# Two of three stored weight sums streamed, the third made on VectorE; residual adds moved to VectorE; down blocks in swapped buffers

## The diff under test

S3 is no longer made by GpSimd in tile 1 and stored; two sums per group are stored and streamed (512 KB in place of 768 KB). In tiles 2 to 8 VectorE makes S3 = A22 - S2 in place, one group ahead, behind the last addition of the group before (`third_sum`); TensorE waits for it ahead of the product with S3. The four residual adds per tile for tiles 3 to 8 go from GpSimd to VectorE, into the down stage. GpSimd's first S4 of the next tile goes from behind the eight combines to ahead of them. The down blocks W11 and W21 change buffers and W22 goes to the other one, so that the first group's weights of the next tile are asked for after the product with W11 (Q1) rather than after that with W21 (Q2), and W22 after Q2. In tile 1 some loads and the statistics of the warm-up tokens come one or two groups later.

```diff
-    sums_h = nc.dram_tensor("sums", [NG * 128, 3 * SLOT], F16).ap()
+    sums_h = nc.dram_tensor("sums", [NG * 128, 2 * SLOT], F16).ap()
...
     def bpiece(i):
-        return wbuf[0 if i == 1 else 1][:, 0:12 * 512]
+        return wbuf[min(i, 1)][:, 0:12 * 512]
...
@@ TensorE, group
             product(pp5, S1, tt(0), True)
+            eng.wait_ge(s_s3, G - NG + 1)
             product(pp7, S3, tt(2), True)
...
@@ ScalarE, store_sums
-            eng.wait_ge(s_sp, g + 1)
             eng.dma_start(sums_h[g * 128:(g + 1) * 128, :],
-                          new_sums(g, S2, 3)).then_inc(s_st[g % 4], 16)
+                          new_sums(g, S2, 2)).then_inc(s_st[g % 4], 16)
...
@@ VectorE
+        def third_sum(G):
+            eng.wait_ge(s_ws[G % 2], n_w(G))
+            eng.wait_ge(s_wb[G % 2], n_w(G))
+            eng.tensor_sub(slot(G, S3), slot(G, A22), slot(G, S2)).then_inc(s_s3, 1)
...
+        def residual(k):
+            eng.wait_ge(s_xt, 64 * (k - 1))
+            for m in range(4):
+                blk = slice(m * D, (m + 1) * D)
+                eng.tensor_add(xnb[:, blk], xnb[:, blk], boutb[:, :]).then_inc(s_r, 1)
...
@@ VectorE, down
                 add(pu[m], 6 + m, pu[m])
+            if k < NT:
+                residual(k + 1)
             eng.wait_ge(s_down, n_q(k, Q2, 1))
...
@@ VectorE, end of group
             add(c21, pp7, u2)
+            if g + 1 < NG:
+                third_sum(G + 1)
...
                 down(k)
+                if k < NT:
+                    third_sum(grp(k + 1, 0))
...
@@ SyncE, stream_down
             eng.wait_ge(s_p, last_p(end(k) - 1))
+            eng.dma_start(bpiece(0), wd_t[:, W11 * 6144:W11 * 6144 + 6144]).then_inc(s_b[0], 16)
+            eng.wait_ge(s_p, last_p(end(k)))
             eng.dma_start(bpiece(1), wd_t[:, W21 * 6144:W21 * 6144 + 6144]).then_inc(s_b[1], 16)
-            eng.wait_ge(s_p, last_p(end(k)))
-            eng.dma_start(bpiece(0), wd_t[:, W11 * 6144:W11 * 6144 + 6144]).then_inc(s_b[0], 16)
-            if k < NT:
-                for j in range(4):
-                    transpose(k + 1, j)
-            eng.wait_ge(s_down, n_q(k, Q1, 1))
+
+        def stream_last(k):
+
+            eng.wait_ge(s_down, n_q(k, Q2, 1))
             eng.dma_start(bpiece(2), wd_t[:, W22 * 6144:W22 * 6144 + 6144]).then_inc(s_b[2], 16)
...
-            if g == 2 and k == 2:
+            if g == (2 if k == 2 else 0):
                 for j in range(4):
-                    transpose(2, j)
+                    transpose(k, j)
+            if g == 1 and k >= 3:
+                stream_last(k - 1)
             if g < 2 and k >= 3:
-                eng.wait_ge(s_down, n_q(k - 1, Q3 if g else Q2, 1))
+                eng.wait_ge(s_down, n_q(k - 1, Q3 if g else Q1, 1))
...
             if g >= 2:
-                eng.wait_ge(s_p, n_p(G - 2, P7))
+                eng.wait_ge(s_p, n_p(G - 2, P5))
+                eng.wait_ge(s_s3, G - 2 - NG + 1)
                 eng.wait_ge(s_s4, G - 2 - NG + 1)
-            eng.dma_start(slot(G, S2, 3), sums_h[rows, :]).then_inc(s_ws[q], 16)
+            eng.dma_start(slot(G, S2, 2), sums_h[rows, :]).then_inc(s_ws[q], 16)
...
@@ GpSimd
-        def weight_diff(g):
-            ...
-            eng.tensor_sub(new_sums(g, S3), first(g, F_A11), first(g, F_A21)).then_inc(s_sp, 1)
...
         for g in range(NG):
-            weight_diff(g)
-            if g == 3:
+            eng.wait_ge(s_sd, g + 1)
+            if g == 1:
+                eng.dma_start(xw[:, 0:2 * D].rearrange("p (j c) -> p j c", c=D),
+                              xe[0:WARM, :].rearrange("(j p) c -> p j c", p=128)).then_inc(s_xw, 16)
+                eng.dma_start(boutb[:, :], bout_h[0:1, :].to_broadcast([128, D])).then_inc(s_bout, 16)
+            if g == 4:
                 eng.dma_start(winT[:, :], win_t[:, :]).then_inc(s_win, 16)
...
             elif k < NT:
-                for j in range(4):
-                    residual(k + 1, j)
+                fourth_sum(grp(k + 1, 0))
             for i, b in enumerate(bord(k)):
                 m, n = b // 2, b % 2
                 combine(k, b)
...
-            if 2 <= k < NT:
-                fourth_sum(grp(k + 1, 0))
```

More of the change, by code:

```diff
@@ L175, in build_nc @@
     s_p, s_d, s_a, s_l = sem("s_p"), sem("s_d"), sem("s_a"), sem("s_l")
-    s_sd, s_sp, s_s4, s_xt, s_t = sem("s_sd"), sem("s_sp"), sem("s_s4"), sem("s_xt"), sem("s_t")
+    s_sd, s_s3, s_s4, s_xt, s_t = sem("s_sd"), sem("s_s3"), sem("s_s4"), sem("s_xt"), sem("s_t")
     s_out = [sem("s_out_even"), sem("s_out_odd")]
@@ L211, in new_sums @@
     def new_sums(g, i, n=1):
-        c = 3 * (g // 2 % 2) + i - S2
+        c = 2 * (g // 2 % 2) + i - S2
         return wbuf[g % 2][:, c * SLOT:(c + n) * SLOT]
@@ L625, in scalar_prog @@
                     gu(1)
+                if g == G_WTR - 1:
+                    ln_apply(0, 0)
+                    ln_apply(0, 1)
                 plain_group(g)
                 store_sums(g)
-                if g == 4:
+                if g == 5:
                     sqrt(0, 0, 2)
@@ L632, in scalar_prog @@
                     eng.activation(dummy_sb[:, :], eps_sb[:, :], AF.Silu)
-                if g == 5:
-                    ln_apply(0, 0)
-                    ln_apply(0, 1)
             if k < NT:
@@ L919, in vector_prog @@
                 first_down()
+                third_sum(grp(2, 0))
             else:
@@ L965, in sync_prog @@
                 eng.wait_ge(s_p, last_p(g - NFIRST))
-                eng.wait_ge(s_sp, g - NFIRST + 1)
             load_first(g)
@@ L991, in sync_prog @@
         stream_down(NT)
+        stream_last(NT)
         p = NT % 2
@@ L1009, in residual @@
             eng.tensor_add(xnb[:, blk], xnb[:, blk], boutb[:, :]).then_inc(s_r, 1)
-        def weight_diff(g):
-            if g >= 4:
-                eng.wait_ge(s_st[g % 4], 16 * (g // 4))
-            eng.wait_ge(s_w1[g % NFIRST], n_w1(g))
-            eng.tensor_sub(new_sums(g, S3), first(g, F_A11), first(g, F_A21)).then_inc(s_sp, 1)
         def load_down(i):
@@ L1021, in load_down @@
             eng.wait_ge(s_sd, NFIRST + i + 1)
-            eng.wait_ge(s_sp, NFIRST + i + 1)
             eng.dma_start(wdfull[:, i * 4 * D:(i + 1) * 4 * D],
@@ L1059, in combine @@
             eng.drain()
-        for j in range(4):
[L1062 to L1065, removed]
-        for g in range(NG):
-            weight_diff(g)
-            if g == 3:
+        for g in range(NG):
+            eng.wait_ge(s_sd, g + 1)
[3 more added lines that the diff above has]
+                eng.dma_start(boutb[:, :], bout_h[0:1, :].to_broadcast([128, D])).then_inc(s_bout, 16)
+            if g == 4:
                 eng.dma_start(winT[:, :], win_t[:, :]).then_inc(s_win, 16)
```

## The computation

```python
xn = layernorm(x)                                  # x: (2, 16384, 1024)
# recurrent branch
u  = einsum('bld,ed->ble', xn, W_in) + b_in
h_t = exp(lambda_log) * h_(t-1) + gamma * u_t      # over the sequence
s  = einsum('bld,ed->ble', h, W_out) + b_out + xn
# feed-forward branch, int weights times 1/127, hidden size 3072
g  = silu( (silu(xn @ wg.T) * (xn @ wu.T)) @ wd.T )
out = x + s * g
```

## Baseline

| | |
|---|---|
| device time, median of 3 runs | 1255.79 us (1252.94 to 1256.73) |
| the profiled execution, its own time | 1245.58 us |
| its span, slowest core / all cores | 1244.0 us / 1227.2 to 1244.0 us |
| TensorE busy | 1148.8 us (92%) |
| VectorE / GpSimd / ScalarE busy | 745.9 (60%) / 645.1 (52%) / 359.8 us (29%) |
| fourth sums on GpSimd (L1029), 84 | 178.4 us, 2124 ns each |
| residual adds on GpSimd (L1009), 32 | 71.4 us, 2257 ns each |
| TensorE in tile 1, waiting for a weight load (L324) | 5.8 us, one wait |
| one group late in a tile: starts of TensorE's A11 products | 871.50 and 877.61 us |
| weight sums streamed from DRAM | 84 loads of 768 KB |

### Its profile

How to read it: one execution, slowest core, us unless ns; L and a number is a source line. 1 busy time by engine, 2 the same in 40 slices (tenths; PEclk the granted TensorE clock), 3 DMA queues, 4 the chain that set the end, 5 groups by cost and what they waited for, 6 DMA issues and landing times.

```text
span 1244.0 us, 22754 instructions; the slowest of 8 cores (1227.2 to 1244.0 us)
## 1 busy us (share of the span) xinstructions
PE 1148.8 (92%) x7592; PEld 748.0 (60%) x7592; DVE 745.9 (60%) x971; ACT 359.8 (29%) x675; POOL 645.1 (52%) x560
## 2 busy tenths in 40 slices
PE   4899999899979999799997999889997999979995
PEld 2354445676448854588446874478644885458842
DVE  4464766677556665566575665746755566556632
ACT  3143123222322332233232323323232333223301
POOL 2261175663665617566175744566365561746606
PEclk9899999999989999899998999989998999989998
DMA  8889923984449845598437965389444984549821
GB/s 270 211 281 271 280 50 109 278 230 130 136 165 281 249 127 156 185 289 232 131 136 242 258 212 135 111 275 271 142 136 153 298 245 123 156 152 259 231 98 67
DMA packets 83906, 241.38 MB, mean 194 GB/s; under 512 B 36048, under 2 KB 36048, under 8 KB 78544
## 3 DMA queue, kind: packets, MB, share of 16 engines
q1 hardware_dynamic: 71472, 187.72, 51.3%
q0 software_dynamic: 9728, 42.73, 10.8%
q10 hardware_dynamic: 2592, 9.48, 1.9%
HBM read 210.81 MB, written 26.21 MB: 191 GB/s over the span
## 4 chain that ended last, share of the span: by engine, by line
PE 64%; POOLq 10%; issue 9%; DMA 7%; POOL 5%; DVE 2%; ACT 1%; DVEq 1%; SPq 1%; ACTq 0%
PE pb L344 35%; PE pb L423 13%; PE pb L386 9%; PE pb L324 5%; POOLq L1056 5%; POOLq L1059 5%; DMA wbuf<-wgu_t 3%; DMA wdfull<-wgu_t 2%; POOL wbuf L1029 2%; PE pb L297 2%; POOL xnb L1009 1%; POOL out L1095 1%; SPq L936 1%; DMA xbuf<-xe 1%; DMA xnbT<-xnb 1%
## 5 line engine op out<-in xcount | busy, mean ns | idle before, releaser
L344 PE MATMUL pb<-tsum,wbuf 128*128 128x256 f16 x2688 | 327.2, 276 | 0.8 <-DVE c L816 0.8
L344 PE MATMUL pb<-xnbT,wbuf 128*128 128x256 f16 x2016 | 260.2, 279 | 57.2 <-POOL wbuf L1029 49.7
L344 PEld LDWEIGHTS pb<-tsum,wbuf 128*128 128x128 f16 x2688 | 265.6, 99 | 35.8 <-issue 1.8
L344 PEld LDWEIGHTS pb<-xnbT,wbuf 128*128 128x128 f16 x2016 | 200.3, 100 | 90.5 <-issue 62.2
L1029 POOL TENSOR_TENSOR wbuf<-wbuf 128x1024 f16<-128x1024 f16 x84 | 178.4, 2124 | 57.1 <-DMA wbuf<-wgu_t 49.5
L541 ACT ACTIVATE silu<-c 128x256 bf16<-128x256 f32 x252 | 104.7, 415 | 196.1 <-DVE c L816 194.9
L1009 POOL TENSOR_TENSOR xnb<-xnb,boutb 128x1024 f16<-128x1024 f16 x32 | 71.4, 2257 | 153.9 <-DMA xnbT<-xnb 153.3
L816 DVE SCALAR_TENSOR_TENSOR c<-pb,pu 128x512 f32<-128x512 f32 x168 | 116.1, 691 | 57.3 <-PE pb L344 56.4
L1037 POOL TENSOR_TENSOR hbT<-c,silu 128x256 f16<-128x256 f32 x84 | 56.3, 671 | 136.1 <-ACT silu L541 135.9
L1057 POOL TENSOR_TENSOR xbuf<-xbuf,c 128x512 f32<-128x512 f32 x64 | 82.9, 1296 | 75.7 <-issue 71.1
L686 DVE TENSOR_TENSOR_SCAN guT<-lam_sb,carry,guT 128x512 bf16<-128x512 f32 x64 | 105.2, 1683 | 26.1 <-ACT guT L516 25.4
(11 more groups left out here) (93 smaller groups left out, 1169.7 us busy)
## 6 DMA issues: line engine op xcount, KB each, us to landing
wbuf<-sums SPq DMA_DIRECT2D x84, 768.0 KB, 5.8
wbuf<-wgu_t SPq DMA_DIRECT2D x84, 512.0 KB, 6.2
wbuf<-wd_t SPq DMA_DIRECT2D x21, 1536.0 KB, 7.9
wbuf<-wgu_t SPq DMA_DIRECT2D x84, 256.0 KB, 5.6
out<-xbuf POOLq DMA_DIRECT2D x31, 512.0 KB, 3.3
xbuf<-xe POOLq DMA_DIRECT2D x7, 2048.0 KB, 13.8
wdfull<-wgu_t SPq DMA_DIRECT2D x12, 1024.0 KB, 14.9
sums<-wbuf ACTq DMA_DIRECT2D x12, 768.0 KB, 9.0
```

What stands on the lines that cost most here:

```text
L344: ins = eng.matmul(bank[:, half * 256:half * 256 + 256], w[:, half * 512 + kc * 128:half * 512 + kc * 128 + 128], rhs(kc), start=(first an ...
```

## Expected

The prediction took TensorE to bound the kernel, with its idle time deciding. It summed 1256 - 26 (tile starts and tile 1) + 35 (inside the groups) to about 1262 us after some slack, between 1228 and 1284.

## Measured

Slower: a run takes 0.56% more time than it did.

The changed kernel takes 1262.39 us (median of 6 runs, 1258.62 to 1267.60) against 1255.45 us for the kernel before (6 runs, 1252.94 to 1258.64): a ratio of 1.0056, 95% interval 1.0039 to 1.0074. It is 7 us slower. (Ratios and mean spans leave out executions in which the cores of a die ran at a lower clock.)

What follows compares the result with a forecast made beforehand.

Steps and rivals of the forecast that it cites:

- the ring: Inside a group: third sum, VectorE's next addition, u4, c22, silu, hidden product, next fourth sum; about 6.6 us against TensorE's 6.1.
- Tile starts: TensorE's wait for GpSimd's fourth sum behind eight combines: about 3.5 us saved at each of six boundaries, 21 us.
- Tile 1: First tile, where a weight load held TensorE for 5.8 us: some 5 us saved.
- Inside the groups: Third sum on VectorE beside GpSimd's fourth sum: 0.5 us lost in each of some 70 groups, 35 us.
- Its 0.55 us: Third sum's end behind the fourth's, estimated as half of the 1.6 us remaining after 255.58, less a second GpSimd wait.
- Shorter sum loads: Streamed sums: shorter loads bring nothing, since TensorE hardly waits for DMA there.
- slack: Unsized allowance in the total: 1256 - 26 + 35 was put at about 1262 us after some slack.
- The way to 1215 us: Faster case, chance of faster 0.33: enough slack inside groups, and whole tile-start waits gone, 7.5 us at six boundaries with their clock.

## Looking back

### Why the prediction was right

The forecast was 1262 us, and 1262.39 us came, 7 us above the kernel before. **The main cause is the ring that it named.** The prediction said that the third sum, put on VectorE, would be issued while GpSimd's fourth sum runs and end some 0.55 us behind it, and that VectorE's next addition, `c22`, its silu, the hidden product and the next fourth sum would wait for it in turn. So it was: in a late group the third sum ends 0.55 us behind the fourth (891.72 and 891.17), and the ring takes 6.38 us a group where TensorE needs 6.11 us. Shown by one added wait that lets the third sum go first: it then takes 0.68 us (median, against 1.80 us), late groups fall from 6.41 to 6.15 us, and the kernel goes from 1.0056 to 0.9969 of the time before, about 11 us. With the third sum alone added to the kernel before, the late groups take 6.42 us and the kernel 1.0059.

The terms of the sum were less good than the sum. They are compared here with the starts of TensorE's groups on all 8 cores in the two profiled executions, tiles 3 to 8 taken six times:

- *Tile starts, 21 us saved because the fourth sum goes ahead of the combines.* Right for the first group: 15.21 to 11.82 us, 20.3 us. Right also in that not more came: `c22` and GpSimd's first hidden product stayed behind the combines (8.4 to 9.4 us and 13.1 to 13.9 us after the tile's first product, both a little later). The reason given, that the early fourth sum takes the time of the residual adds, holds: in tile 7 the residual adds had held the first combine 3.2 us behind the silu that it reads, and the early sum holds it 2.4 us. But what the first group gave, the second (6.63 to 7.70 us, 6.4 us in all) and the fourth (6.34 to 7.64 us, 7.8 us) took back for 14 of the 20 us. The prediction stopped at the first group; this is its missing step. At the second group TensorE is earlier, while GpSimd is no earlier there; that this is why it takes longer is argued only. The fourth group is slow because of the 2 MB load of the next input: with it asked for behind the sixth group the fourth falls to 6.40 us, and in tile 8, which loads no input, it takes 6.43 us in the changed kernel against 7.52 to 8.73 us in tiles 3 to 7.
- *Tile 1, some 5 us saved.* Wrong. The wait of 5.8 us at the fifth group came back as 4.9 us for the eighth group's weights, and the second tile's groups start 0.4 us earlier (mean of 8 cores).
- *Inside the groups, 35 us at 0.5 us for 70 groups.* The mechanism was right and the term mis-sized. The ring is 6.38 us, not about 6.6: 0.27 us a group. The prediction kept the way from VectorE's first addition to the next fourth sum as it was, 3.89 us (873.75 to 877.64); in the changed kernel it took 3.78 us (891.65 to 895.43), and the addition began 0.07 us ahead of the recorded end of the third sum. Its 0.55 us, too, was not worked out to the end: half of 1.6 us is 0.8 us, and what was taken off had no figure. Over nine groups (the third, and the fifth to twelfth) of tiles 3 to 8 the change lost 14.0 us. Tile 2, where VectorE also makes other weight sums, lost 7.6 us; with the third sum first only 2.0 us of that come back. What is left is in part VectorE's time and not the ring: the sixth group of tile 2 then takes 8.15 us, 0.69 us more than before, which is as long as the third sum itself. Together the term is 22 us.
- *Shorter sum loads, nothing saved.* Nothing was, but TensorE's waits for the streamed sums, none in the profile before, came to 5.7 us in the profile after.

Minus 0.4, minus 20.3, plus 14.2, plus 21.7 is 15 us, the difference of the mean spans of the two profiles (1236.7 and 1252.1 us). The timed difference is 7 us, since the profiled execution of before was a quick one (mean span 1243.8 us in other executions); in which term the 8 us lie is not known, so each may be off by some us. The prediction's own terms, minus 26 and plus 35, give 1265 us, and it took 3 us off as slack without a row.

So the hit is in part luck. A price inside the groups that was too large by 13 us covered a give-back of 14 us that was not seen. The rest, 5 us of tile 1 that did not come and the 3 us of slack, went under in the 8 us by which the two profiles overstate the change.

*The way to 1215 us*, with all waits at tile starts gone, was not near: with the ring taken apart the kernel stands at 0.9969 (0.9928 to 1.0011), and that is not told from the kernel before.

What stays open: with the third sum made in tile 1 and streamed as before, the rest of the change alone measured 1.0068 (1.0027 to 1.0110) though its groups inside the tiles ran at 6.15 us. Its trace shows a fourth group of 8.51 us and, in 29 of 48 tile starts, combines that end late, because GpSimd's last three adds stand up to several us behind its own output stores, for what is not known; moving the input load did not help (1.0145). Why the input load cost the kernel before next to nothing (fourth group 6.34 us) was not isolated; that TensorE's long wait at the tile's start had left the weights a lead is argued only.

### What to carry to other kernels

Before a sum is moved to VectorE, look at what GpSimd runs at that instant and at who waits for both: a 0.7 us instruction that queues behind a 2.1 us one can close a ring longer than TensorE's group (6.38 against 6.11 us), while the same two in the other order cost next to nothing where VectorE has idle time left. Where it has none, as in tile 2, the order does not help: the added instruction costs its own time. When a long wait is removed, follow the stream several groups on: a load that cost nothing beside it can become the next wait, as the input load did here. A total that comes out right does not bear out its terms; compare them stage by stage.

### What was not expected of the hardware

VectorE's third sum took 0.68 us with GpSimd quiet and up to 2.39 us beside it, and GpSimd's product 1.12 us in place of 0.67 us when the third sum had come in first: they go one after the other. The Trainium skill, page "SBUF — State Buffer", section "SBUF: two separate sides", says that the two share a pair of ports under an exclusive lock, held for the whole instruction by the one that starts first, where VectorE reads two operands from SBUF and GpSimd reads SBUF too; the trace agrees (0.68 us alone against 1.44 us behind a fourth sum that had started 1.23 us earlier, with its last 0.55 us behind that sum's end).

The granted clock of TensorE fell after short waits too. Stretches of both kernels at the first group's end (before, then after): engines' busy time, then the granted clock.

```profile
959.60:962.80 3.20, 3.10 (x15) 2.26 (x16) 0.69 (x1) 0.28 (x1) 2.19 (x3) 0.50 0.45 125
```

```profile
975.40:978.70 3.30, 3.28 (x16) 2.31 (x17) 2.09 (x4) 1.25 (x3) 0.24 (x1) 0.50 0.53 175
```

Behind one wait of 7.56 us, and behind two of 1.87 and 2.35 us with one product between them, the clock stood at 0.50, the lower of its two levels (1.2 GHz), and eight matmuls took 1.86 us in place of 1.03 us. So in this tile the shorter waits gave back none of what the clock costs.
